# A convolution-and-attention block with a gated feed-forward layer: tokens by phase in blocks of 120 pooled pixels, chunks of 480

## The edit

Tokens are now in blocks of 120 pooled pixels (five rows of 24; the fifth block has 96), and within a block by phase: all upper left pixels, then all upper right ones, and so on. A chunk is 4 times 120 = 480 columns, so there are five chunks, 20 tiles of 120 tokens and 30 pairs; in the last chunk 384 of the 480 columns are multiplied. What follows from it and what comes with it:

- The four tokens of a pooled pixel share one projected value, so the gelu is written once for 576 columns (`go`), five tiles are projected instead of 18, and `add_x` reads the result with a broadcast over the four phases. `add_x(0)` needs the first of these projections, the others need all.
- `QKV_ORDER` takes Q first, V's first block early and the other four last. All 15 blocks are pooled by DVE straight out of PSUM. The last two K blocks are pooled between Q's taps, the last four V blocks behind them.
- V's convolution is halved: 288 pixels on DVE (nine taps in series, their gaps filled with the small `rsqrt` operations), 288 on PE with nine more diagonal matrices, of which four stand ahead of the spread and five behind it; ACT adds the bias (`v_half`). K's first half is convolved ahead of the projections of V's last four blocks. ACT takes the squares of Q and K.
- POOL fills the rows of `xn_hi` and `xn_lo` at the program's start, normalises tile 2 and then makes six diagonals; the other three of K and nine of V come behind the low parts of the weights.
- Half of the `x_scores` (10 tiles) stand behind the third projection, the other ten behind the attention's projections. `idle(3, 3)` and `idle(6, 0)` are gone, and so are the two projections in the loop.
- SP loads `xs` ahead of w1 and w2. The first layer norm begins with four tiles instead of six.
- `WHOLE` is pairs 0 to 3: the first chunk's last two pairs are multiplied in rounded parts in layer two.

The diff, cut to its core:

```diff
-CH = 384
-NCH = TOK // CH
-TPC = CH // 128
-NT = TOK // 128
+BR = 5
+BPX = BR * POOL
+BLOCKS = (BPX,) * 4 + (PIX - 4 * BPX,)
+NB = len(BLOCKS)
+PH = 4
+CH = PH * BPX
+NT = NB * PH
...
+LN1_FIRST = PH
...
+QKV_ORDER = ((Q, 0), (K, 0), (V, 0), (Q, 1), (Q, 2), (K, 1), (Q, 3), (K, 2), (Q, 4), (K, 3), (K, 4),
+             (V, 1), (V, 2), (V, 3), (V, 4))
+QKV_BANKS = (0, 1, 2, 6, 7)
+QK_TURNS = {Q: (1, 2), K: (0, 7)}
+TURN_BEFORE = {0: (0,), 3: (1, 2), 4: (3,), 6: (4,)}
+XG_FIRST = 10
...
+WHOLE = (0, 1, 2, 3)
...
+            sp.dma_start(xs[:, :], x).then_inc(x_in, 16)
...
-            pool.memset(vraw[C:C1, :], 1.0).then_inc(go_one, 1)
+            pool.memset(go[:, :], 1.0).then_inc(go_one, 1)
+            pool.wait_ge(go_one, 1)
+            pool.memset(xn_hi[C:C1, :].bitcast(F32), 1.0).then_inc(hl_rows, 1)
+            pool.memset(xn_lo[C:C1, :].bitcast(F32), 0.0).then_inc(hl_rows, 1)
+            pool.wait_ge(hl_rows, 2)
+            pool.wait_ge(ln1_rstd, 1)
+            normalise(2, xte, normed)
             pool.wait_ge(cst_in, 16)
             pool.wait_ge(par_in, 32)
-            for t in range(5):
-                diagonal(t)
...
+            for t in range(6):
+                diagonal(t, K, t)
...
-            pool.wait_ge(w_lo, 2 * E)
-            pool.memset(xn_hi[C:C1, :].bitcast(F32), 1.0).then_inc(hl_rows, 1)
-            pool.memset(xn_lo[C:C1, :].bitcast(F32), 0.0).then_inc(hl_rows, 1)
-            pool.wait_ge(hl_rows, 2)
+            for t in range(6, 9):
+                diagonal(t, K, t)
+            for t in range(9):
+                diagonal(9 + t, V, t)
...
+            act.wait_ge(vconv_done, 1)
+            act.activation(half(vc, 1), bank(5, cols=HP), ACT.Identity, bias=conv_bias(V)).then_inc(v_half, 1)
+            act.wait_ge(go_one, 1)
+            for b, i, j in ((0, 0, BPX), (0, BPX, HP), (1, HP, PIX)):
+                act.wait_ge(av_done, b + 1)
+                act.activation(go[0:C, i:j], bank(b, cols=j - i, at=i - b * HP), ACT.Gelu).then_inc(go_done, 1)
...
+                dve.tensor_reduce(padded(g)[:, 1 + BR * c:1 + BR * c + rows, 1:1 + POOL],
+                                  out_of(QKV_BANKS[n % 5], c).rearrange("p y (a b) -> p a b y", b=POOL),
+                                  AX.X, ALU.max).then_inc(pool_done, 1)
...
+                if t == 1:
+                    pool_block(9)
+                if t == 3:
+                    pool_block(10)
+            for n in range(11, 15):
+                pool_block(n)
...
+                for t in range(1, 9):
+                    yield
+                    dve.wait_ge(v_tap, t)
+                    dve.scalar_tensor_tensor(o, tap(V, t, 0), w(t), o, ALU.mult, ALU.add).then_inc(v_tap, 1)
+                yield
...
+            for _ in range(3):
+                next(v_conv)
+            dve.wait_ge(ssq_done, 3)
+            need(mark(dve.tensor_tensor(ssq[:, 1:2], ssq[:, 1:2], ssq[:, 2:3], ALU.add)))
+            for _ in rsqrt(rn, slice(0, 2), ssq[:, 0:2], 1e-24, ALU.max):
+                next(v_conv, None)
+            for _ in v_conv:
...
+                dve.wait_ge(x2p_done, 1 if c == 0 else 2)
...
+            def v_convolve(t):
+                if t == 0:
+                    pe.wait_ge(pool_done, projected(V, NB - 1))
+                    pe.wait_ge(k_ready, 2)
+                pe.wait_ge(diag_set, 9 + t + 1)
+                ins = pe.matmul(bank(5, cols=HP), diag[:, (9 + t) * C:(10 + t) * C], tap(V, t, 1), start=(t == 0),
+                                stop=(t == 8))
+                if t == 8:
+                    ins.then_inc(vconv_done, 1)
...
+                if n == 3:
+                    pe.wait_ge(x_in, 16)
+                    x_scores(0, XG_FIRST)
+                if n == 11:
+                    k_convolve(0)
...
+            for t in range(4):
+                v_convolve(t)
             pe.wait_ge(rnorm_done, 1)
...
-                ins = pe.matmul(bank(5, 128, E, at=k * E), xs[:, k * 128:(k + 1) * 128], g1[:, :], start=True, stop=True)
-            ins.then_inc(xg_done, 1)
-            idle(3, 3)
+            for t in range(4, 9):
+                v_convolve(t)
...
-            project(3)
-            idle(6, 0)
+                pe.matmul(bank((3, 6)[b], cols=HP), pars[:, P_PROJ:P_PROJ + C], half(go, b), start=True,
+                          stop=True).then_inc(proj_done, 1)
+            pe.wait_ge(x2t_added, 1)
+            for c in range(1, NB):
+                ins = project(c)
+            ins.then_inc(x2p_done, 1)
+            x_scores(XG_FIRST, NT).then_inc(xg_done, 1)
             turn2(0)
 
...
-                if n == 0:
-                    project(4)
-                    project(5)
```

More of the change, by code:

```diff
@@ L81, with projected @@
 IDLE_START = 18
-def before(n, group):
-    return sum((g == V) == (group == V) for g, _ in QKV_ORDER[:n])
+def projected(g, c):
+    return QKV_ORDER.index((g, c)) + 1
 def owner(k):
-    return k % 3
+    return (0, 1, 2, 0)[k % PH]
 def owner2(k):
-    return (0, 1, 0)[k] if k < 3 else k % 3
+    return (0, 1, 0, 0)[k] if k < PH else (0, 1, 2, 0)[k % PH]
 def owned(k, who, of):
@@ L379, in _, with conv_bias, k_evict @@
             take(4)
-            take(5)
             act.wait_ge(w2_in, 16)
             act.activation(w2_hi[:, :], w2s[:, :], ACT.Copy).then_inc(w_hi, 1)
-            for c in range(2, NCH):
-                copy_v(c)
+            def conv_bias(g):
+                return pars[0:C, P_BDW + g:P_BDW + g + 1]
+            def k_evict(b):
+                act.wait_ge(kconv_done, b + 1)
+                act.activation(half(qkc, b, PIX), bank((3, 5)[b], cols=HP), ACT.Identity,
+                               bias=conv_bias(K)).then_inc(k_ready, 1)
@@ L458, in _ @@
             keep(3)
-            take2(5)
-            for n in range(8, NCH * NPAIR):
+            for n in range(8, NB * NPAIR):
                 gelu(n)
@@ L669, in _ @@
             next(steps)
-            add_x(2)
-            next(steps)
             stats2(6)
@@ L865, in _, with scores @@
-            pe.wait_ge(pool_done, 12)
-            pe.wait_ge(v_copied, NCH)
-            pe.wait_ge(q_tap, 18)
-            for b in range(2):
-                turn_pixels(Q, b)
-            for b in range(2):
-                pe.wait_ge(k_ready, b + 1)
-                turn_pixels(K, b)
+            def scores(j):
+                return pe.matmul(bank(6, cols=C), qkt[:, j * C:(j + 1) * C], qkt[:, PIX + j * C:PIX + (j + 1) * C],
+                                 start=(j == 0), stop=(j == TB - 1))
@@ L873, in _ @@
+            pe.wait_ge(pool_done, projected(K, NB - 1))
+            pe.wait_ge(k_ready, 1)
+            turn_pixels(K, 0)
+            k_convolve(1)
+            pe.wait_ge(q_tap, 18)
+            pe.wait_ge(pool_done, projected(V, NB - 1))
+            turn_pixels(Q, 0)
+            turn_pixels(Q, 1)
+            pe.wait_ge(k_ready, 2)
+            turn_pixels(K, 1)
+            pe.wait_ge(qkt_copied, 2)
+            for j in range(TB // 2):
+                scores(j)
             pe.wait_ge(qkt_copied, 4)
-            for j in range(TB):
-                ins = pe.matmul(bank(6, cols=C), qkt[:, j * C:(j + 1) * C], qkt[:, PIX + j * C:PIX + (j + 1) * C],
-                                start=(j == 0), stop=(j == TB - 1))
+            for j in range(TB // 2, TB):
+                ins = scores(j)
@@ L885, in _ @@
-            ins.then_inc(xg_done, 1)
-            idle(3, 3)
+            for t in range(4, 9):
+                v_convolve(t)
             pe.wait_ge(att_ready, 1)
             pe.transpose(bank(6, cols=C, at=128), att_blk[:, :], ident[0:C, 0:C]).then_inc(att_turned, 1)
-            pe.wait_ge(v_tap, 18)
+            pe.wait_ge(v_tap, 9)
             pe.wait_ge(att_copied, 1)
-            for b in range(2):
-                pe.matmul(bank(b, cols=HP), att_t[:, :], half(vc, b), start=True, stop=True).then_inc(av_done, 1)
+            pe.matmul(bank(0, cols=HP), att_t[:, :], half(vc, 0), start=True, stop=True).then_inc(av_done, 1)
@@ L895, in project @@
+            pe.wait_ge(v_half, 1)
+            pe.matmul(bank(1, cols=HP), att_t[:, :], half(vc, 1), start=True, stop=True).then_inc(av_done, 1)
             def project(c):
-                pe.wait_ge(go_done, c + 1)
-                if c >= 2:
-                    pe.wait_ge(x2t_added, c - 1)
-                for t in range(TPC):
-                    k = c * TPC + t
-                    ins = pe.matmul(bank(6 + c % 2, 128, XW, at=t * XW), go[:, k * 128:(k + 1) * 128], pars[:, P_PROJ:P_PROJ + XW], start=True,
-                                    stop=True)
```

508 lines of the change are left out of this document (251 added, 257 removed).

## The program it belongs to

```python
# attention block: layer norm over channels, then
qkv = jnp.einsum('bchw,oc->bohw', x, w_qkv) + b_qkv[None, :, None, None]
qkv = qkv.reshape(b, 3 * c, hs, DS, ws, DS).max(axis=(3, 5))
qkv = lax.conv_general_dilated(qkv, w_dw, (1, 1), 'SAME', feature_group_count=3 * c, ...)
q, k, v = jnp.split(qkv, 3, axis=1)
attn = jnp.einsum('bhcn,bhdn->bhcd', q, k) * temperature[None]      # q, k normalised over pixels
out = _topk_softmax(attn, C // 2) @ v * a1 + ...                    # four cuts, 8 heads of 12 channels
out = jax.nn.gelu(out, approximate=False)
out = jnp.repeat(jnp.repeat(out, DS, axis=2), DS, axis=3)
out = jnp.einsum('bchw,oc->bohw', out, w_proj) + b_proj[None, :, None, None]
# feed-forward block: layer norm over channels, 4 experts 96 -> 384 -> 96, the best two of them weighted
h = jax.nn.gelu(jnp.einsum('bsd,edh->ebsh', x, w1) + b1[:, None, None, :], approximate=False)
y = jnp.einsum('ebsh,ehd->ebsd', h, w2) + b2[:, None, None, :]
```

## Where the time went without the edit

| what | value |
|---|---|
| runs | 162.36, 162.44, 166.05 us; median 162.44 |
| profiled execution | 161.47 us |
| its span, first to last instruction | 159.7 us |
| mean granted clock of TensorE | 0.891 |
| PE busy | 138.8 us (87%) |
| DVE busy | 122.2 us (77%) |
| ACT busy | 76.8 us (48%) |
| POOL busy | 24.5 us (15%) |

### One profiled run, no edit

One profiled execution on the slowest core, in us unless ns is written; L12 is line 12 of the kernel. 1 busy time (PEld: TensorE's weight loads), 2 busy tenths in 40 slices (PEclk: granted clock), 3 DMA queues, 4 the chain that ended last, 5 costly groups with the idle time before them and its releaser, 6 DMA issues.

```text
span 159.7 us, 2018 instructions
## 1 busy us (share of the span) xinstructions
PE 138.8 (87%) x668; PEld 110.1 (69%) x669; DVE 122.2 (77%) x328; ACT 76.8 (48%) x126; POOL 24.5 (15%) x36
## 2 busy tenths in 40 slices
PE   7968999954704989999999999999999999999980
PEld 2434446623504967758656789989999999999970
DVE  5799579999997500935999746999977869769693
ACT  3046653003300035122396596666776666677730
POOL 8774299500000000000040000000000000000000
PEclk9999999995555555569999999999999999999999
DMA  5996000000000000000000699801001000000101
GB/s 147 315 263 141 0 4 0 0 0 0 0 0 0 0 0 0 2 0 4 0 2 0 172 252 269 203 3 55 19 4 39 0 0 14 23 4 0 37 0 37
DMA packets 4337, 8.02 MB, mean 50 GB/s; under 512 B 1886, under 2 KB 3302, under 8 KB 4232
## 3 DMA queue, kind: packets, MB, share of 16 engines
q1 hardware_dynamic: 4070, 7.45, 18.1%
q10 hardware_dynamic: 258, 0.45, 1.0%
HBM read 6.98 MB, written 0.92 MB: 50 GB/s over the span
## 4 chain that ended last, share of the span: by engine, by line
PE 58%; DVE 29%; ACT 4%; issue 4%; DMA 3%; ACTq 0%; SPq 0%; DVEq 0%
PE psum L810 12%; PE psum L814 11%; PE psum L811 11%; PE psum L847 5%; PE psum L884 5%; DVE qkc L576 4%; DVE vc L576 4%; PE psum L901 4%; PE psum L971 3%; DMA xte<-xt 3%; DVE qkc L572 3%; DVE h_lo L744 2%; PE psum L807 2%; DVE aw L562 2%; DVE pooled L587 2%
## 5 line engine op out<-in xcount | busy, mean ns | idle before, releaser
L744 DVE TENSOR_TENSOR h_lo<-hf,h_hi 128x768 fp32r<-128x768 f32 x30 | 28.6, 957 | 12.1 <-ACT hf L425 11.5
L424 ACT ACTIVATE h_hi<-psum 128x768 fp32r<-128x768 f32 x30 | 24.3, 812 | 18.7 <-PE psum L814 18.6
L425 ACT ACTIVATE hf<-psum 128x768 f32<-128x768 f32 x36 | 28.9, 803 | 3.2 <-PE psum L814 3.2
L810 PE MATMUL psum<-xn_hi,w_hi 97*128 97x384 f32 x72 | 26.3, 365 | 0.7 <-ACT xn_hi L415 0.7
L814 PE MATMUL psum<-xn_lo,w_hi 97*128 97x384 f32 x72 | 24.6, 341 | 0.0
L811 PE MATMUL psum<-xn_hi,w_lo 97*128 97x384 f32 x72 | 24.3, 337 | 0.0
L810 PE MATMUL psum<-h_hi,w_hi 128*96 128x384 f32 x60 | 20.4, 341 | 0.6 <-DVE h_lo L744 0.5
L814 PE MATMUL psum<-h_lo,w_hi 128*96 128x384 f32 x60 | 20.3, 339 | 0.0
L811 PE MATMUL psum<-h_hi,w_lo 128*96 128x384 f32 x60 | 20.1, 336 | 0.0
L810 PEld LDWEIGHTS psum<-xn_hi,w_hi 97*128 97x128 f32 x72 | 13.5, 188 | 2.6 <-issue 1.7
L847 PE MATMUL psum<-xn,pars 97*96 97x384 f32 x36 | 13.1, 496 | 1.1 <-ACT xn L354 1.1
(11 more groups left out here) (142 smaller groups left out, 213.4 us busy)
## 6 DMA issues: line engine op xcount, KB each, us to landing
gb<-gates SPq DMA_DIRECT2D x4, 576.0 KB, 7.0
xs<-x SPq DMA_DIRECT2D x1, 864.0 KB, 11.9
out<-xs SPq DMA_DIRECT2D x6, 144.0 KB, 1.9
xte<-xt SPq DMA_DIRECT2D x2, 300.0 KB, 4.8
w1s<-w SPq DMA_DIRECT2D x1, 576.0 KB
w2s<-w SPq DMA_DIRECT2D x1, 576.0 KB, 8.6
vraw<-gates SPq DMA_DIRECT2D x1, 576.0 KB, 13.1
xn<-gates SPq DMA_DIRECT2D x1, 576.0 KB, 13.8
```

Of the source, the lines that this page charges most:

```text
L424: act.activation(cols(h_hi, n % HB, 2 * CH).rearrange("p (j n) -> p j n", n=CH), src, ACT.Gelu)
L425: act.activation(cols(hf, n % HB, 2 * CH).rearrange("p (j n) -> p j n", n=CH), src, ACT.Gelu).then_inc(gelu_done, 1)
L744: dve.tensor_tensor(h_lo[:, s], hf[:, s], h_hi[:, s].bitcast(F32), ALU.subtract).then_inc(h_split, 1)
L810: pe.matmul(o, w_h, m_h, start=start, stop=False)
```

## On the chip

Change in run time: -6.9%.

The changed kernel takes 151.18 us (median of four runs, 149.92 to 155.14) against 162.40: a ratio of 0.9308, 95% interval 0.9209 to 0.9407. The forecast was faster, 156.5, in a range from 149.4 to 161: side and range hold, but the gain is 11.2 where 5.9 was forecast, and the time lies nearer to the rival of the early clock (149.4) than to the forecast.

The account below looks back on a forecast made before the run. It took a chain passing from DVE (to 50 us) to PE, then the loop's PE, as the bound. Terms 1.1 - 1.9 - 4.9 + 0.8 - 1.0 = -5.9 took 162.44 to 156.5 us, range 149.4 to 161.

Parts of the forecast that it names:

- rival of the early clock: PE's clock is full from the scores on, thanks to V's dense matmuls: 149.4 us, chance 0.18.
- Start to R: Program start until the first layer norm's scale is ready: POOL's fills hold DVE's small operations, +1.1 us.
- R to B: First layer norm's scale until `rblk` starts: Q's taps start earlier and DVE has less of V, -1.9 us.
- PE now ends later than that, and this is the new wait: Before `rblk`: PE's turns, scores and four V matmuls end after DVE, setting `rblk` at 39.9 us after the first scale.
- at full clock -3.9: First scale to `rblk`, other end of the estimate: -3.9 us if PE runs at full clock there.
- The diagonals: Q's taps on DVE: 0.1 us lost per POOL diagonal; rival, each waits a whole diagonal, 161.3 us, chance 0.11.
- B to A: `rblk` start until `att_t` is copied: turning no longer waits for gate matmuls, -4.9 us.
- A to F: `att_t` copied to the loop's first matmul: table load exposed, gate matmuls there, half clock, +0.8 us.
- F to the end: Loop's first matmul to the end: fewer or cheaper records, less a half-clock beginning, -1.0 us.
- half-clock start: Loop's beginning: 4 us at half clock before PE's clock rises, costing 2.0 us.
- The clock falls at the front: PE's clock drops in its wait ahead of the first turn, costing some 2.4 us: 158.9 us, chance 0.05.
- K's second half at half clock: PE's clock falls waiting for K's diagonals and stays down through K's convolution, +4.5 us: 161.0 us, chance 0.10.

Follow-up runs that it names:

- late fills: Changed kernel with the fills of xn_hi and xn_lo moved behind POOL's last diagonal: 152.24 us, ratio 0.9293.
- warm front: Changed kernel plus nine matmuls on zeros between the second small gate matmul and the first turn: 148.92 us, ratio 0.9144.
- kernel with V on DVE: Changed kernel with the nine front matmuls on zeros, V convolved wholly on DVE, its diagonals and PE matmuls removed: 152.97 us, ratio 0.9327.
- kernel before kept warm: Kernel before the change plus 15 and 34 matmuls on zeros in PE's two long waits: 158.60 us, ratio 0.9811.
- whole pairs: Pairs 4 and 5 whole again in layer two, on the changed kernel with zero matmuls throughout, gate matmuls and table load moved (143.05): 145.98 us, ratio 0.8917.
- first profile: First of two profiled executions of the unaltered changed kernel: span 152.7 us.
- the second: Second profiled execution of the unaltered changed kernel, from its rerun: span 148.6 us.

## Looking back

### Why the prediction was right, and where its sizes were off

**Start to R, +1.1, measured +0.4.** The mechanism is right: `rs_v` waited for the fills (1.88, and 0.17 without them). The size was off by 0.7: the fills ended at 7.25, so `rs_v` was through by 7.29 where 7.67 was forecast (7.5 and its own 0.17), and the chain behind it took 9.25 - 7.29 = 1.96 where 9.95 - 7.67 = 2.28 was (the forecast's own terms, 7.5 and 2.43, add up to 9.93). And as the late fills show, only 0.43 of the hold is to be had, since DVE next waits for a piece of x.

**R to B, -1.9, measured -4.6.** This is the step that failed: "PE now ends later than that, and this is the new wait." It doesn't; PE waits 1.19 for `rqt`. DVE's own sum came close: R + 37.1 forecast, 45.75 + 0.16 - 9.25 = 36.7 measured. That is in part luck, for within it the taps come 1.3 later than forecast, by the front's clock, and what follows is 1.7 shorter (a block's pooling, 0.69 by columns and 0.65 in the forecast, took 0.64 to 0.65); with the warm front `rqt` is done at R + 34.3 and B is at R + 34.9.

What was wrong was to take PE's prices at half clock. The last V block was pooled at 40.41, R + 31.2, as forecast (R + 31.0). Behind it 21 records were priced at 0.19 and took 0.10, and eight at 0.494 and took 0.26, so PE was through at R + 35.5, 3.4 sooner than 31.0 + 4.0 + 3.9. (With 0.75 these give R + 39.7 and not 39.9, and the bound at full clock halved V's four matmuls but left the 21 records at 0.19.) What DVE itself saved, 4.6 in all: Q's third tap operation starts at R + 20.5 instead of R + 21.4, for the two ahead of it, no longer held by the fills, take 0.98 instead of 4.11, and the front's clock took most of that back; from there to `rqt` it is 16.0 instead of 19.5, with half of V's taps gone; and `rqt` to `rblk` is 0.2 shorter.

I carried the clock of the kernel before over to a program in which its reason, PE's waits for DVE, is gone. These were, before (us in total, times, longest):

```profile
PE psum L879 <- DVE rqt L599: 6.6, 1, 6.6
PE psum L854 <- DVE qkc L576: 3.3, 1, 3.3
```

Now V's projections, K's second half and V's matmuls fill them, and the clock was 1.00 from 24 to 50. The kernel with V on DVE shows the reason from the other side: the wait is back at 6.0 and the clock falls at 42. The bound "at full clock -3.9" had the right side; the rival of the early clock, too, but it let the clock stay up to the end, which only the kernels with fillings do.

**The diagonals.** The rival's price is refuted: four taps that lie wholly beside POOL's diagonals (31.33 to 33.41, diagonals from 28.46 to 35.12) took 2.08, 0.52 each; paying for a whole diagonal, they would have taken some 0.9. Without diagonals beside them they follow each other at 0.43. So a diagonal costs a tap 0.1, as forecast; nine of them cost 0.61 (the kernel with V on DVE). But the taps are not free of the diagonals: they ran in step, one to one, and each of the four ended 0.12 to 0.13 after the end of a diagonal. The fills, put beside Q's last taps in the late-fills kernel, did nothing of the kind:

```profile
35.36 4.72 DVE L608 SCALAR_TENSOR_TENSOR qkc<-pooled,pars,qkc 96x288 f32<-96x288 f32 x10
38.30 2.09 POOL L351 MEMSET xn_hi<- 1x2400 f32 x1
```

The last four of these taps, from 38.29 on, lie beside the fill and follow each other at 0.43. The lock of which the Trainium skill speaks ("SBUF — State Buffer", "SBUF: two separate sides") holds a VectorE operation with two SBUF inputs only against a GpSimd operation that reads SBUF. The trace agrees with that: the diagonals read and the fills only write. `aw` and `rs_v`, with one input each, are held as well: they ended with the last subtraction and the last fill. What the forecast's rival had wrong is the price: a tap did not pay for a whole diagonal on top of its own time.

**B to A, -4.9, measured -5.0.** Right to 0.1, turning at DVE's heels (1.30 of wait for `att_blk`). The kernel before kept warm gets 3.4 of it with its gate matmuls in place, and the kernel with V on DVE gets 4.85 at half clock with them gone: either suffices for most, so they don't add. (The forecast's upper end, 1.25 later than the chain, is 0.75 by its own terms, 4.9 - 0.6 - 3.55.)

**A to F, +0.8, measured +0.6.** Right, and for the reasons given: load behind `av_done`, gate matmuls on the path, half clock. The three were taken away one by one: 0.8, 1.2, and 3.7 with the clock.

**F to the end, -1.0, measured -2.5.** The price of records holds: whole pairs gave 0.60 where 0.62 was worked out, and the first profile has a whole pair in 1.61. Two terms were off. The half-clock start was there, to about 67.8, 4.3 us, but cost 1.2 and not 2.0, for with it gone F to the end is only 85.08 - 83.86 shorter. In the two kernels with gate matmuls and table load moved it lasted about 6 us and cost 2.0: each such us costs about 0.3 and not the 0.5 forecast. And with a full clock the loop is 3.7 shorter than before, of which 2.6 were forecast from records; the other 1.1, where 0.4 was put down to fewer chunk edges, is a remainder that no run tried.

**The front.** "The clock falls at the front", held at 0.05, came to pass in both profiles of the unaltered kernel and cost 2.3 and 6.3. K's second half at half clock didn't happen in either; the front's fall reaches B by two ways. One is the rounding of the weights, which ACT does behind the turns of x: POOL's first subtraction began at 26.33 in the first profile, 21.60 in the second and 20.41 with the front warm. The other is the pooling of PE's projections, behind which `aw` began at 29.32, 26.24 and 23.07.

### What to carry to other kernels

Don't carry the clock of the kernel before over to the new order: list PE's waits in the new program first, then price its records by the clock that those waits leave. Matmuls on zeros in four waits of one chain took the changed kernel's ratio from 0.926 (0.9184 to 0.9337) to 0.9077 (0.90 to 0.9154) on the same chip, so such fillings are worth trying in a kernel whose PE has several waits in a row. Where a hold is removed, look for what is late next: here a DMA took back three quarters of it.
